# Graph and slice attention: `W_fx` behind the slice sums, edge sums cleared from another queue, 832 edge steps

## The chip, the cores and the metric

The program runs on one core of a Trainium2 chip. The metric is the device time of one execution in microseconds (us); the time before is the median of three runs.

## The reference

The input is `x` (6250 nodes of 256 features, float32) and 100,000 edges (`src`, `dst`), sorted by `dst`. The reference normalises rows and adds, in turn, a graph layer (sums of `xn[src]` by `dst`, then a linear map) together with four layers of linear attention and feed-forward; a mixture of experts; an edge attention with a linear attention beside it; and last the slice attention, which the change touches:

```python
fx_mid = (x @ W_fx + b_fx).reshape(B, N, H, D).transpose(0, 2, 1, 3)
x_mid = (x @ W_x + b_x).reshape(B, N, H, D).transpose(0, 2, 1, 3)
slice_weights = jax.nn.softmax((x_mid @ W_slice + b_slice) / temp, axis=-1)
slice_norm = slice_weights.sum(axis=2)
slice_token = jnp.einsum('bhnc,bhng->bhgc', fx_mid, slice_weights)
slice_token = slice_token / (slice_norm[..., None] + 1e-05)
```

with 8 heads of 64 features and 64 slices (8 x 64 = 512 columns). The tokens attend to each other, and each node takes its mix of them.

## The kernel before, in words

The node features `X` stay in SBUF as 50 tiles of 125 rows, worked on as 25 pairs. Each stage is a `phase`: a barrier of all engines, then one program per engine (SP, GpSimd, VectorE, ScalarE, TensorE), tied by semaphores that are cleared at its start. Most loops over pairs are hardware loops of two pairs a turn (`pairs`, L59), with the first and last pairs written out. `hold` is a wait followed by an increment of an unused semaphore.

**Prelude** (`prelude`, the first large stage). SP loads edges and `X`, stores the edge tiles to DRAM, then stores each of five chunks of normalised `X` to `xn_d` as ScalarE finishes it (L1057), then three lists of 896 step numbers, 4 bytes an element (L1060), then clears two DRAM tensors `edges.acc` of 6400 x 257 floats from a row of zeros, one packet of 1028 bytes per row (L1062). Behind them it waits for GpSimd's 14 gathers and stores `src_steps` (L1065). The stage ends when the lists and `src_steps` have landed; the clearing is waited for by GpSimd in the next stage, before its first scatter-add into `edges.acc` (`move`). ScalarE normalises chunk by chunk (L1163), each behind VectorE's statistics. VectorE turns the gathered indices into the tables `step_src` and `step_rel`.

An edge step is one tile of 128 edges against one tile of 125 nodes; the prelude lists them by counting, from the sorted `dst`, how many tiles end before each step. `STEPS` of them (L969), 16 to a loop turn, drive two stages of the edge attention: **scores** (`edge_scores`: GpSimd gathers 128 rows of 2080 bytes per step, VectorE multiplies and reduces them, SP stores parts of them) and **edge sum** (`edge_sum`: SP loads four steps at a time, GpSimd multiplies by the weights, TensorE sums by a one-hot, VectorE adds to `acc`). The mixer's stages walk over 850 steps of the same lists with counts of their own.

**Slice stage** (`slice_assign`, phase `slassign`). For pair `p`: VectorE normalises two tiles into `h` (L219), two pairs ahead. TensorE transposes them into `psT` (L229), ScalarE copies them to `hT` (L241), and TensorE multiplies `hT` by `Wxs` into `lp` and by `Wfx` into `fp` (both L2621), one pair ahead. VectorE adds the bias (L2546), takes the row maxima (L2548) and subtracts them (L2550); ScalarE takes the exponentials (L2594); VectorE sums and inverts (L2563, L2565); GpSimd divides into `W` (L2581) and adds `W` to `norms` (L2586). ScalarE copies `fp` to `fx` (L2600), and TensorE adds the products of `fx` and `W`, four of 128 x 128 per tile, to the bank `tk` (L2634), which a matmul by zeros has cleared (L2613). At the end VectorE copies `tk` to `tokens` (L2570), and `slice_mix` begins. A float32 matmul appears as two matmul records.

## Time and profile before

| | |
|---|---|
| time, median of 3 runs (lowest to highest) | 6590.13 us (6588.39 to 6597.60) |
| the profiled execution's own time | 6609.53 us |
| its span, from the first instruction to the last | 6607.8 us |
| mean granted TensorE clock | 0.928 of full speed |
| instructions | 122,715 |
| prelude and the constants before it | 0 to 165.2 us |
| scores | about 4122 to 5236 us |
| edge sum | about 5326 to 6028 us |
| slice stage | 6181 to 6450 us |

The profile is of one execution. PE is TensorE's matmul and PEld its weight load, DVE is VectorE, ACT is ScalarE, POOL is GpSimd and SPq is SP's queue of DMA issues. Times in a timeline count from the start of the span. Idle time stands in brackets before the instruction that ended it, with what released it; "PEq L47" there is the barrier at the start of a stage. The DMA share is the mean busy share of the 16 DMA engines as summed from their packets; it can pass 1 where packets overlap.

### The profile page before, as it was taken

The numbers are of one execution on the slowest core, as the hardware profiler recorded it, in microseconds if no ns is written. First come the engines' busy times: TensorE is split into PE (matmuls) and PEld (weight loads), VectorE is DVE, ScalarE is ACT, GpSimd is POOL, SyncE is SP. The second block draws the span as 40 slices with busy tenths as digits, with TensorE's granted clock in tenths as the row PEclk, the third lists the DMA queues.
The fourth block names the chain that finished last, engine by engine and source line by source line (L and its number), as shares of the span: only waits on it lengthen the run. The fifth ranks groups of instructions, "written<-read, shape, count | busy, mean of one in ns | idle before, by whom it ended". The sixth has DMA issues, their size and how long they took to land. (4 is left out here: it accounts for less than half of the span.)

```text
span 6607.8 us, 122715 instructions
## 1 busy us (share of the span) xinstructions
PE 5443.4 (82%) x24338; PEld 4142.6 (63%) x24339; DVE 3958.2 (60%) x11964; ACT 2228.2 (34%) x5602; POOL 3133.7 (47%) x2825
## 2 busy tenths in 40 slices
PE   0779998899979999899968978777777568888797
PEld 0668887788868887688856767444444333335556
DVE  3656665556645665444464434777777777777563
ACT  1435555455545555444413321222222110001221
POOL 0415443344415444255540000777777468888442
PEclk9989999899989999899989989888887689999898
DMA  9636664466626665466650011999999745551001
GB/s 175 123 87 116 120 122 92 91 123 117 120 66 121 118 119 101 86 129 126 111 156 14 0 35 62 306 311 314 311 312 313 208 132 166 167 167 63 7 0 44
DMA packets 607437, 883.39 MB, mean 134 GB/s; under 512 B 76226, under 2 KB 479952, under 8 KB 607172
## 3 DMA queue, kind: packets, MB, share of 16 engines
q1 hardware_dynamic: 416612, 543.23, 27.2%
q0 software_dynamic: 190688, 338.64, 26.2%
q8 instruction: 48, 0.79, 0.0%
q14 instruction: 89, 0.73, 0.0%
HBM read 589.34 MB, written 292.30 MB: 133 GB/s over the span
## 5 line engine op out<-in xcount | busy, mean ns | idle before, releaser
L1467 POOL DMA_INDIRECT edge_sums<-both_e_comb,both_e_sidx x600 | 958.3, 1597 | 1315.3 <-ACT both_e_comb L1515 752.1
L2049 POOL DMA_INDIRECT scores_rows<-kv_d,scores_idx x848 | 834.2, 984 | 914.7 <-ACT scores_idx L1221 646.5
L2099 PE MATMUL scores_qe_ps<-Q,scores_hotT 125*128 x1696 | 726.1, 519 | 278.7 <-DVE scores_prod L2112 252.2
L1263 POOL TENSOR_TENSOR sum_wr<-sum_rows,MK_SC 128x264 f32<-128x264 f32 x848 | 602.5, 722 | 190.5 <-DMA sum_rows<-v_steps_d 105.0
L1276 PE MATMUL sum_sums_ps<-sum_wr,sum_hot 128*125 128x264 f32 x1696 | 550.7, 422 | 149.4 <-POOL sum_wr L1263 131.5
L2099 PEld LDWEIGHTS scores_qe_ps<-Q,scores_hotT 125*128 125x128 f32 x1696 | 328.0, 241 | 481.8 <-issue 462.7
L769 PE MATMUL both_hid_ps<-both_hbT,m_W 128*128 128x250 f32 x2400 | 613.8, 378 | 6.6 <-ACT both_hbT L667 6.6
L791 PE MATMUL both_ff_ps<-m_W,both_gelu 128*125 128x256 f32 x2400 | 616.4, 379 | 0.4
L1276 PEld LDWEIGHTS sum_sums_ps<-sum_wr,sum_hot 128*125 128x125 f32 x1696 | 250.8, 186 | 449.1 <-POOL sum_wr L1263 358.8
L1467 POOL DMA_INDIRECT edge_sums<-last_e_comb,last_e_sidx x200 | 317.9, 1589 | 361.2 <-ACT last_e_comb L1515 168.9
L2112 DVE TENSOR_TENSOR scores_prod<-scores_rows,scores_qe_ps 128x256 f32<-128x256 f32 x848 | 356.0, 420 | 173.8 <-DMA scores_rows<-kv_d,scores_idx 145.2
L791 PEld LDWEIGHTS both_ff_ps<-m_W,both_gelu 128*125 128x125 f32 x2400 | 425.5, 187 | 53.5 <-ACT both_gelu L691 1.6
L769 PEld LDWEIGHTS both_hid_ps<-both_hbT,m_W 128*128 128x128 f32 x2400 | 425.9, 192 | 43.7 <-ACT both_hbT L667 8.5
L2069 ACT COPY scores_hotT<-scores_turned_ps 125x128 f32<-125x128 f32 x848 | 225.7, 266 | 652.7 <-PE scores_qe_ps L2099 643.1
L1289 DVE TENSOR_TENSOR acc<-acc,sum_sums_ps 125x264 f32 x848 | 362.4, 427 | 135.8 <-PE sum_sums_ps L1276 90.0
L1506 PE MATMUL both_e_bank_ps<-both_e_rows,both_e_many 125*128 125x257 f32 x1200 | 366.9, 387 | 36.6 <-ACT both_e_many L1499 36.6
L561 DVE TENSOR_TENSOR X<-X,both_att_ps 125x512 f32 (+1 forms) x75 | 51.6, 688 | 526.8 <-PE both_att_ps L781 526.8
L691 ACT ACTIVATE both_gelu<-both_hid_ps,m_b 128x250 f32<-128x250 f32 x600 | 281.7, 469 | 220.3 <-PE both_hid_ps L769 220.3
L2118 DVE TENSOR_REDUCE scores_part<-scores_prod 128x8 f32<-128x256 f32 x848 | 349.7, 412 | 0.1
L1515 ACT COPY both_e_comb<-both_e_bank_ps 128x257 f32<-128x257 f32 x600 | 224.6, 374 | 310.8 <-PE both_e_bank_ps L1506 302.6
L2086 PE MATMUL scores_turned_ps<-ident,scores_hot 128*125 128x128 f32 x850 | 291.5, 343 | 9.8 <-DVE scores_hot L1214 9.6
L241 ACT COPY comb_hT<-comb_psT_ps 128x250 f32<-128x250 f32 x50 | 15.9, 371 | 790.0 <-PE comb_psT_ps L229 790.0
(620 smaller groups left out, 11225.7 us busy)
## 6 DMA issues: line engine op xcount, KB each, us to landing
v_steps_d<-scores_rows SPq DMA_DIRECT2D x212, 528.0 KB
sum_rows<-v_steps_d SPq DMA_DIRECT2D x212, 528.0 KB, 3.5
both_e_rows<-xn_d SPq DMA_DIRECT2D x600, 128.0 KB, 3.8
both_e_srow<-src_steps SPq DMA_DIRECT2D x75, 512.0 KB, 6.3
last_e_rows<-xn_d SPq DMA_DIRECT2D x200, 128.0 KB, 5.5
both_qin<-q_d SPq DMA_DIRECT2D x75, 250.0 KB
q_d<-both_q SPq DMA_DIRECT2D x75, 250.0 KB
scores_rows<-kv_d,scores_idx POOLq DMA_INDIRECT x848, 5.8
```

What stands on the lines that cost most here:

```text
L769: last = pe.matmul(hid[:, n % 2, 0:PT], M["W1"][:, c, n * 128:(n + 1) * 128], hbT[:, b, c, :], start=(c == 0), stop=(c == HALVES - 1))
L791: last = pe.matmul(bank_ff[0:TP, 0, t * D:(t + 1) * D], gelu[:, n, t * TP:(t + 1) * TP], M["W2"][:, n, :], start=(n == 0), stop=(n == bloc ...
L1263: pool.tensor_tensor(heads(wr[:, slot, :]), heads(rows[:, u // LOAD, u % LOAD, :]), w.unsqueeze(2).to_broadcast([EP, H1, HEAD + 1]), ALU.m ...
L1276: pe.matmul(sums[0:TP, slot, 0:VW], hot[:, u, :], wr[:, slot, :], start=True, stop=True).then_inc(s["summed"], 1)
L1289: v.tensor_tensor(a, a, sums[0:TP, u % SUM_SLOTS, 0:VW], ALU.add).then_inc(s["added"], 1)
L1467: pool.indirect_dma_start(self.acc[u % REPLICAS], bass.IndirectOffsetOnAxis(ap=self.sidx[:, b, u:u + 1], axis=0), self.comb[:, b % self.de ...
L1506: pe.matmul(self.bank[:, 0, 0:D + 1], self.many[:], self.rows[0:TP, u, :], start=True, stop=True).then_inc(s["e_mm"], 1)
L2049: pool.indirect_dma_start(rows[:, u, :], None, kv_d, bass.IndirectOffsetOnAxis(ap=idx[:, u // 4, u % 4:u % 4 + 1], axis=0)).then_inc(ring[ ...
L2086: pe.transpose(turned[0:TP, u % 2, 0:EP], hot[:, u % UNROLL, :], G["ident"][:]).then_inc(s["hot_turned"], 1)
L2099: pe.matmul(qe[:, u % 4, 0:D], hotT[:, u % 2, :], tile_of(Q, n[u % 4]), start=True, stop=True).then_inc(s["q_ps"], 1)
L2112: v.tensor_tensor(prod[:, u % 2, :], rows[:, u, 0:D], qe[:, u % 4, 0:D], ALU.mult).then_inc(s["prod"], 1)
L2118: v.tensor_reduce(part[:, u % 4, :], prod[:, u % 2, :].rearrange("p (h e) -> p h e", e=HEAD), X_AXIS, ALU.add).then_inc(s["part"], 1)
```

## The change

Three things change. In the prelude, the clearing of `edges.acc` goes from SP's queue to ScalarE's: it is issued after the second chunk of `X`, from a tile `blank` of 10 x 257 zeros per partition that GpSimd clears, in packets of 10,280 bytes, 640 for each tensor. ScalarE waits for both at the end of the stage. `STEPS` goes from 848 to 832.

In the slice stage `x @ W_fx` is no longer made per node. TensorE sums the products of the normalised rows `h` and the slice weights `W` over all nodes into two banks `met` (256 x 512 numbers), and `W_fx` is applied once at the end: two copies to SBUF, one by VectorE and one by ScalarE, and eight products of 128 columns into `tk`. `h` gets four slots instead of two, `lp` four banks. TensorE's projection runs two pairs ahead of the sums. ScalarE copies `hT` of a pair directly ahead of that pair's exponentials, no longer one pair earlier. All loops of the stage are written out over the 25 pairs (`all_pairs`), and GpSimd's `hold`s become plain waits.

The diff, cut to its core:

```diff
+
+def all_pairs(eng, main, ahead=None, early=None):
+
+    if early:
+        early(0)
+        early(1)
+    if ahead:
+        ahead(0)
+    for p in range(PAIRS):
+        if early and p + 2 < PAIRS:
+            early(p + 2)
+        if ahead and p + 1 < PAIRS:
+            ahead(p + 1)
+        main(p)
...
-STEPS = 848
+STEPS = 832
...
+CLEAR_ROWS = 10
...
+    sems = dict(pad=0, load=0, table=0, stepd=0, ps=0, iota=0, steps=0, turned=0, link=0, blank=0, diag=0, listed=0,
...
+        blank = sb("blank", [128, CLEAR_ROWS * (D + 1)])
...
+            pool.memset(blank[:], 0.0).then_inc(s["blank"], 1)
             pool.wait_ge(s["table"], 32)
             pool.wait_ge(s["steps"], 1)
...
                 sp.dma_start(dst.rearrange("k p -> p k"), src[:], allow_slow_non_contiguous=True).then_inc(s["stepd"], 16)
-            for a in edges.acc:
-                sp.dma_start(a.rearrange("(p r) c -> p r c", p=128),
-                             G["zeros"][:].unsqueeze(1).to_broadcast([128, ACC_ROWS // 128, D + 1])).then_inc(edges.cleared, 16)
             sp.wait_ge(gathered, 16 * 2 * STEP_BLOCKS)
             sp.dma_start(G["src_steps"].rearrange("(k p) e -> p k e", p=128), got["src"][:]).then_inc(s["stepd"], 16)
             sp.wait_ge(s["stepd"], 64)
...
+                if n == 1:
+                    act.wait_ge(s["blank"], 1)
+                    for a in edges.acc:
+                        act.dma_start(a.rearrange("(p k r) c -> p k (r c)", p=128, r=CLEAR_ROWS),
+                                      blank[:].unsqueeze(1).to_broadcast([128, ACC_ROWS // 128 // CLEAR_ROWS, CLEAR_ROWS * (D + 1)])
+                                      ).then_inc(edges.cleared, 16)
             act.wait_ge(s["var"], LOADS + 1)
             act.activation(std[:], std[:], ACT.Sqrt).then_inc(s["std"], 1)
+            act.wait_ge(edges.cleared, 16 * REPLICAS)
...
+SLOTS_H = 4
...
-    sems = dict(load=0, lg_ps=0, lg_read=2, fx_ps=4, fx_sb=2, m=0, z=0, sub=0, exp=0, w=4, norm=1, sliced=2, init=0,
-                done=0, **hT_sems())
+    sems = dict(load=0, lg_ps=0, lg_read=0, m=0, z=0, sub=0, exp=0, w=0, norm=0, sliced=0, init=0, met=0, met_sb=0, done=0,
+                **hT_sems())
...
         Wfx = sb("Wfx", [128, HALVES, SI])
-        h, hT = sb("h", [TP, 2, 2, D]), sb("hT", [128, 2, HALVES, PT])
+        h, hT = sb("h", [TP, SLOTS_H, 2, D]), sb("hT", [128, 2, HALVES, PT])
         lg = sb("lg", [TP, 2, 2, SI])
-        fx = sb("fx", [TP, 2, 2, SI])
         m, z = sb("m", [TP, 2, 2, SH]), sb("z", [TP, 2, 2, SH])
-        psT, lp, fp, tk = ps("psT"), ps("lp", 2), ps("fp", 2), ps("tk")
+        met_sb = sb("met", [128, HALVES, SI])
+        psT, lp, met, tk = ps("psT"), ps("lp", 4), ps("met", HALVES), ps("tk")
...
-            def logits(p, b):
+            def logits(p):
                 for t in range(2):
-                    q, x = 2 * p + t, lg[:, b, t, :]
+                    q, x, mx = 2 * p + t, lg[:, p % 2, t, :], m[:, p % 2, t, :]
                     v.wait_ge(s["lg_ps"], q + 1)
-                    v.wait_ge(s["w"], q + 1)
-                    v.tensor_tensor(x, lp[0:TP, t, :], bxs[:], ALU.add).then_inc(s["lg_read"], 1)
-                    v.wait_ge(s["lg_read"], q + 3)
-                    v.tensor_reduce(m[:, b, t, :], heads(x), X_AXIS, ALU.max).then_inc(s["m"], 1)
+                    if p > 1:
+                        v.wait_ge(s["w"], q - 3)
+                    v.tensor_tensor(x, lp[0:TP, q % 4, :], bxs[:], ALU.add).then_inc(s["lg_read"], 1)
+                    v.wait_ge(s["lg_read"], q + 1)
+                    v.tensor_reduce(mx, heads(x), X_AXIS, ALU.max).then_inc(s["m"], 1)
                     v.wait_ge(s["m"], q + 1)
-                    v.tensor_tensor(heads(x), heads(x), m[:, b, t, :].unsqueeze(2).to_broadcast([TP, SH, SG]),
+                    v.tensor_tensor(heads(x), heads(x), mx.unsqueeze(2).to_broadcast([TP, SH, SG]),
                                     ALU.subtract).then_inc(s["sub"], 1)
 
-            def early(p, b):
-                normalise_pair(v, G, s, h, p, b)
-                if isinstance(p, int) and p == 1:
-                    logits(0, 0)
-
-            def main(p, b):
-
+            def early(p):
+                if p >= SLOTS_H:
+                    v.wait_ge(s["sliced"], p - SLOTS_H + 1)
+                normalise_pair(v, G, s, h, p, p % SLOTS_H)
+                if p == 1:
+                    logits(0)
...
+            def main(p):
                 for t in range(2):
-                    v.wait_ge(s["exp"], 2 * p + t + 1)
-                    v.wait_ge(s["w"], 2 * p + t + 1)
-                    v.tensor_reduce(z[:, b, t, :], heads(lg[:, b, t, :]), X_AXIS, ALU.add).then_inc(s["z"], 1)
-                    v.wait_ge(s["z"], 4 * p + 1 + 2 * t)
-                    v.reciprocal(z[:, b, t, :], z[:, b, t, :]).then_inc(s["z"], 1)
-                if not isinstance(p, int) or p + 1 < PAIRS:
-                    logits(p + 1, 1 - b)
-            pairs(v, main, early=early)
+                    q, zq = 2 * p + t, z[:, p % 2, t, :]
+                    v.wait_ge(s["exp"], q + 1)
+                    if p > 1:
+                        v.wait_ge(s["w"], q - 3)
+                    v.tensor_reduce(zq, heads(lg[:, p % 2, t, :]), X_AXIS, ALU.add).then_inc(s["z"], 1)
+                    v.wait_ge(s["z"], 2 * q + 1)
+                    v.reciprocal(zq, zq).then_inc(s["z"], 1)
+                if p + 1 < PAIRS:
+                    logits(p + 1)
+            all_pairs(v, main, early=early)
+            v.wait_ge(s["met"], 1)
+            v.tensor_copy(met_sb[:, 0, :], met[:, 0, :]).then_inc(s["met_sb"], 1)
             v.wait_ge(s["done"], 1)
             v.tensor_copy(tokens[:], tk[:, 0, :].rearrange("p (j g) -> p j g", j=SJ))
...
+            def divide(p):
                 for t in range(2):
                     q = 2 * p + t
-                    hold(pool, s["z"], 4 * p + 2 + 2 * t)
-                    wq = tile_of(W, q)
-                    pool.tensor_tensor(wq.rearrange("p (h g) -> p h g", g=SG),
-                                       lg[:, b, t, :].rearrange("p (h g) -> p h g", g=SG),
-                                       z[:, b, t, :].unsqueeze(2).to_broadcast([TP, SH, SG]), ALU.mult).then_inc(s["w"], 1)
-                    hold(pool, s["w"], q + 5)
-                    hold(pool, s["norm"], q + 1)
-                    pool.tensor_tensor(norms[:], norms[:], wq, ALU.add).then_inc(s["norm"], 1)
-            pairs(pool, divide)
+                    pool.wait_ge(s["z"], 2 * q + 2)
+                    pool.tensor_tensor(W[:, q, :].rearrange("p (h g) -> p h g", g=SG),
+                                       lg[:, p % 2, t, :].rearrange("p (h g) -> p h g", g=SG),
+                                       z[:, p % 2, t, :].unsqueeze(2).to_broadcast([TP, SH, SG]), ALU.mult).then_inc(s["w"], 1)
+                    pool.wait_ge(s["w"], q + 1)
+                    if q:
+                        pool.wait_ge(s["norm"], q)
+                    pool.tensor_tensor(norms[:], norms[:], W[:, q, :], ALU.add).then_inc(s["norm"], 1)
+            all_pairs(pool, divide)
...
-            def exponentials(p, b):
+            def exponentials(p):
                 for t in range(2):
                     act.wait_ge(s["sub"], 2 * p + t + 1)
-                    act.activation(lg[:, b, t, :], lg[:, b, t, :], ACT.Exp).then_inc(s["exp"], 1)
-
-            def main(p, b):
-                for t in range(2):
-                    act.wait_ge(s["fx_ps"], 2 * p + t + 5)
-                    act.wait_ge(s["sliced"], p + 1)
-                    act.copy(fx[:, b, t, :], fp[0:TP, t, :]).then_inc(s["fx_sb"], 1)
-                if not isinstance(p, int) or p + 1 < PAIRS:
-                    exponentials(p + 1, 1 - b)
-
-            def ahead(p, b):
-                affine_evacuate(act, s, psT, hT, None, None, p, b, (s["fx_ps"], 2 * p + 2))
-                if isinstance(p, int) and p == 0:
-                    exponentials(0, 0)
-            pairs(act, main, ahead)
+                    act.activation(lg[:, p % 2, t, :], lg[:, p % 2, t, :], ACT.Exp).then_inc(s["exp"], 1)
+
+            def main(p):
+                affine_evacuate(act, s, psT, hT, None, None, p, p % 2, (s["lg_ps"], max(2 * p - 2, 0)))
+                exponentials(p)
+            all_pairs(act, main)
+            act.wait_ge(s["met"], 1)
+            act.copy(met_sb[:, 1, :], met[:, 1, :]).then_inc(s["met_sb"], 1)
...
             pe.wait_ge(s["load"], 16)
-            pe.matmul(tk[:, 0, :], G["zeros"][:, 0:128], Wxs[:, 0, :], start=True, stop=False, skip_group_check=True)
-
-            def project(p, b):
+
+            def ahead(p):
+                turn_pair(pe, G, s, h, psT, p, p % SLOTS_H)
                 pe.wait_ge(s["hT_ready"], p + 2)
-                for bank, w, free, ready in ((lp, Wxs, "lg_read", "lg_ps"), (fp, Wfx, "fx_sb", "fx_ps")):
-                    for t in range(2):
-                        pe.wait_ge(s[free], 2 * p + t + 1)
-                        for c in range(HALVES):
-                            mm = pe.matmul(bank[0:TP, t, :], hT[:, b, c, t * TP:(t + 1) * TP], w[:, c, :],
-                                           start=(c == 0), stop=(c == 1))
-                        mm.then_inc(s[ready], 1)
-
-            def ahead(p, b):
-                turn_pair(pe, G, s, h, psT, p, b)
-                project(p, b)
-
-            def sums(p, b):
-                pe.wait_ge(s["w"], 2 * p + 6)
-                pe.wait_ge(s["fx_sb"], 2 * p + 4)
                 for t in range(2):
-                    for j in range(SJ):
-                        mm = pe.matmul(tk[:, 0, j * 128:(j + 1) * 128], fx[:, b, t, j * 128:(j + 1) * 128],
-                                       W[:, bass.ds(2 * p + t, 1), j * 128:(j + 1) * 128].rearrange("p a g -> p (a g)"),
-                                       start=False, stop=(isinstance(p, int) and t == 1), skip_group_check=True)
+                    q = 2 * p + t
+                    if p > 1:
+                        pe.wait_ge(s["lg_read"], q - 3)
+                    for c in range(HALVES):
+                        mm = pe.matmul(lp[0:TP, q % 4, :], hT[:, p % 2, c, t * TP:(t + 1) * TP], Wxs[:, c, :],
+                                       start=(c == 0), stop=(c == 1))
+                    mm.then_inc(s["lg_ps"], 1)
+
+            def sums(p):
+                pe.wait_ge(s["w"], 2 * p + 2)
+                for t in range(2):
+                    for c in range(HALVES):
+                        mm = pe.matmul(met[:, c, :], h[:, p % SLOTS_H, t, c * 128:(c + 1) * 128], W[:, 2 * p + t, :],
+                                       start=(p + t == 0), stop=(p + t == PAIRS), skip_group_check=True)
                 mm.then_inc(s["sliced"], 1)
-            pairs(pe, sums, ahead)
-            pe.wait_ge(s["sliced"], PAIRS + 2)
-            pe.sem_inc(s["done"], 1)
+            ahead(0)
+            ahead(1)
+            for p in range(PAIRS):
+                if p + 2 < PAIRS:
+                    ahead(p + 2)
+                sums(p)
+            pe.wait_ge(s["sliced"], PAIRS)
+            pe.sem_inc(s["met"], 1)
+            pe.wait_ge(s["met_sb"], 2)
+            for j in range(SJ):
+                cols = slice(j * 128, (j + 1) * 128)
+                for c in range(HALVES):
+                    mm = pe.matmul(tk[:, 0, cols], Wfx[:, c, cols], met_sb[:, c, cols], start=(c == 0), stop=(c == 1))
+            mm.then_inc(s["done"], 1)
```

## Rows read from the trace of the kernel before

**Rows 1.** The page's busy time by engine: us, share of the span, instructions.

```profile
PE 5443.4 (82%) x24338; PEld 4142.6 (63%) x24339; DVE 3958.2 (60%) x11964; ACT 2228.2 (34%) x5602; POOL 3133.7 (47%) x2825
```

**Rows 2.** Timeline, first stage: start us, us, engine, line, operation, [idle before, releaser].

```profile
51.18 0.21 ACT L1160 ACTIVATE pre_std<-pre_std 125x10 f32<-125x10 f32 x1 [2.60 <-DVE pre_std L1090]
...
79.49 36.63 SPq L1062 DMA_DIRECT2D edge_sums<-zeros  x2
...
116.17 34.04 SPq L1065 DMA_DIRECT2D src_steps<-pre_got_src  x1
...
165.32 0.06 DVE L1421 MEMSET first_e_rows<- 128x2 f32 x1 [82.83 <-PEq L47]
```

**Rows 3.** Issue of the clearing transfers on SP: ns min/median/max, first and last start.

```profile
L1062 SPq DMA_DIRECT2D edge_sums<-zeros x2: 743/18292/35842, 79.5 to 80.3; - x2
```

**Rows 4.** Windows: stretch, length, each engine's busy us, TensorE clock, DMA share, GB/s.

```profile
48.60:79.50 30.90, 3.25 (x14) 2.85 (x14) 28.27 (x109) 15.82 (x34) 13.44 (x14) 1.00 0.80 229
79.50:91.00 11.50, 0.00 (x0) 0.00 (x0) 2.81 (x6) 0.12 (x1) 0.00 (x0) 1.00 1.22 40
91.00:157.00 66.00, 0.00 (x0) 0.00 (x0) 0.00 (x0) 0.00 (x0) 0.00 (x0) 1.00 1.11 191
...
158.00:160.00 2.00, 0.00 (x0) 0.00 (x0) 0.00 (x0) 0.00 (x0) 0.00 (x0) 1.00 0.76 148
```

**Rows 5.** DMA queues, 371 to 375 us, while 4 KB weight rows are loaded.

```profile
DMA packets 810, 1.53 MB, mean 383 GB/s; under 512 B 16, under 2 KB 576, under 8 KB 810
```

**Rows 6.** Windows of line 2112 (scores): stretch, length, busy us (products), clock, DMA.

```profile
4400.00:4800.00 400.00, 130.57 (x311) 0.81 0.97 313
...
5199.50:5232.40 32.90, 7.17 (x17) 0.57 0.87 193
```

**Rows 7.** Window of line 1263 (edge sum), the same columns.

```profile
5330.00:6018.00 688.00, 602.26 (x848) 0.99 0.52 165
```

**Rows 8.** Timeline of TensorE in the slice stage, one pair in steady state.

```profile
6414.37 3.69 PE L2621 MATMUL slassign_lp_ps<-sl_Wxs,slassign_hT 128*125 128x512 f32 x8 [0.89 <-ACT slassign_hT L241]
6417.90 3.60 PE L2621 MATMUL slassign_fp_ps<-slassign_Wfx,slassign_hT 128*125 128x512 f32 x8
6421.34 1.95 PE L2634 MATMUL slassign_tk_ps<-sl_W,slassign_fx 125*128 x16
6423.12 0.59 PE L229 MATMUL slassign_psT_ps<-ident,slassign_h 125*128 125x125 f32 x4
6424.60 3.69 PE L2621 MATMUL slassign_lp_ps<-sl_Wxs,slassign_hT 128*125 128x512 f32 x8 [0.89 <-ACT slassign_hT L241]
```

**Rows 9.** Timeline of VectorE and ScalarE, the same pair.

```profile
6416.39 0.69 DVE L2546 TENSOR_TENSOR slassign_lg<-slassign_lp_ps,sl_bxs 125x512 f32<-125x512 f32 x1 [3.76 <-PE slassign_lp_ps L2621]
...
6420.49 0.73 DVE L219 TENSOR_SCALAR slassign_h<-X,rstd,shift 125x256 f32<-125x256 f32 x2
...
6422.65 0.20 DVE L2565 RECIPROCAL slassign_z<-slassign_z 125x8 f32<-125x8 f32 x1
...
6420.61 0.63 ACT L2594 ACTIVATE slassign_lg<-slassign_lg 125x512 f32<-125x512 f32 x1 [1.42 <-DVE slassign_lg L2550]
...
6423.83 0.64 ACT L241 COPY slassign_hT<-slassign_psT_ps 128x250 f32<-128x250 f32 x2 [2.60 <-PE slassign_psT_ps L229]
```

**Rows 10.** Timeline, VectorE and GpSimd at an early pair.

```profile
6202.77 1.26 POOL L2586 TENSOR_TENSOR sl_norms<-sl_norms,sl_W 125x512 f32<-125x512 f32 x1 [0.34 <-POOL sl_W L2581]
...
6203.06 1.52 DVE L2550 TENSOR_TENSOR slassign_lg<-slassign_lg,slassign_m 125x512 f32<-125x512 f32 x1
```

**Rows 11.** Timeline of TensorE at the end of the slice stage.

```profile
6434.82 3.69 PE L2621 MATMUL slassign_lp_ps<-sl_Wxs,slassign_hT 128*125 128x512 f32 x8 [0.89 <-ACT slassign_hT L241]
...
6445.68 3.17 PE L2634 MATMUL slassign_tk_ps<-sl_W,slassign_fx 125*128 125x128 f32 x16 [1.94 <-POOL sl_W L2581]
...
6450.51 2.04 PE L2730 MATMUL slmix_p_ps<-sl_norms,ones 125*128 125x512 f32 x2 [1.66 <-PEq L47]
```

**Rows 12.** Timeline of TensorE at the start of the slice stage.

```profile
6184.91 2.08 PE L2613 MATMUL slassign_tk_ps<-sl_Wxs,zeros 128*128 128x512 f32 x2 [7.33 <-DMA slassign_Wfx<-in_L_ffn_W_fx_dram]
```

More of the change, by code:

```diff
@@ L1001, in prelude @@
     cuts = (slice(0, SPRAY), slice(SPRAY, TP))
-    sems = dict(pad=0, load=0, table=0, stepd=0, ps=0, iota=0, steps=0, turned=0, link=0, diag=0, listed=0,
+    sems = dict(pad=0, load=0, table=0, stepd=0, ps=0, iota=0, steps=0, turned=0, link=0, blank=0, diag=0, listed=0,
                 var=0, std=0, moved=0, norm=0, **{f"x{n}": 0 for n in range(LOADS)})
@@ L2574, in _ @@
             pool.wait_ge(s["init"], 1)
-            def divide(p, b):
+            def divide(p):
                 for t in range(2):
                     q = 2 * p + t
-                    hold(pool, s["z"], 4 * p + 2 + 2 * t)
-                    wq = tile_of(W, q)
-                    pool.tensor_tensor(wq.rearrange("p (h g) -> p h g", g=SG),
-                                       lg[:, b, t, :].rearrange("p (h g) -> p h g", g=SG),
-                                       z[:, b, t, :].unsqueeze(2).to_broadcast([TP, SH, SG]), ALU.mult).then_inc(s["w"], 1)
-                    hold(pool, s["w"], q + 5)
-                    hold(pool, s["norm"], q + 1)
-                    pool.tensor_tensor(norms[:], norms[:], wq, ALU.add).then_inc(s["norm"], 1)
```

## The prediction

> **What bounds the kernel now.** No single engine does: TensorE is busy for 82% of the span and the others for 34 to 60% [rows 1], so I read the three places that the diff touches, each by the wait that ends last there.
>
> The first stage, by its timeline: the two transfers that clear `edges.acc` keep SP issuing for 36.6 us, the one behind them (`src_steps`) is stuck in issue until 150.2 us, and the next stage begins at 165.3, with VectorE idle for 82.8 us [rows 2]. The first clearing transfer issues in 0.74 us, the second takes 35.8 [rows 3]: the queue is full, and everything behind waits. The windows show the 16 DMA engines saturated to the end (share 1.11), but at 191 GB/s [rows 4]. So the stage ends when the DMA work does.
>
> The scores stage (848 steps), by its windows: 1.29 us per step (400/311) with the DMA share at 0.97 and 313 GB/s. Only the last 17 products come 1.94 us apart (32.9/17), at 193 GB/s [rows 6]. The reference has 782 edge tiles and 49 node borders, so 831 real steps: the last 17 of 848 are padding, whose 128 indices all name one row.
>
> The edge sum, by its window: GpSimd's 848 products fill the stage, 688/848 = 0.811 us apart [rows 7].
>
> The slice stage, by TensorE's timeline of one pair: project 3.53 (start to start), second projection 3.44, token sums 1.78, transposes and the wait for `hT` 1.48, together 10.23 us [rows 8]. TensorE waits only 0.9 us in it, while VectorE waits 3.8 for the first projection [rows 9]. TensorE bounds it, 24 such periods from first to last projection.
>
> **The change, part by part.**
>
> Clearing. 13.16 MB (2 x 6425 KB) leave SP's queue and are issued by ScalarE behind the second chunk, at 48.6 us (its idle 2.6 us starts there [rows 2]). The two issues cost at most 0.74 us each [rows 3] and fit in that idle time; if they didn't, the third chunk's norms would come that much later. The 1280 packets of 10,280 bytes don't fill the queue that took 6400 in one go. `blank` is a memset of 2570 columns on GpSimd, which then waits for the step lists in any case: nothing. On SP, `src_steps` is no longer behind the clearing. ScalarE's new wait for `cleared` has nothing behind it; only the stage's end waits for it.
>
> As the engines are saturated, I add up their work from 48.6 on. What is done today up to 79.5 is 0.80 x 30.9 = 24.7 us, the 4-byte writes of the step lists take 11.5 (share 1.22 at 40 GB/s) [rows 4], `src_steps` (0.46 MB at 229 GB/s) 2.0. The clearing with 10 KB packets is nowhere in the trace. Its bounds: at 191 GB/s as now, 68.9 us [rows 4]; at the 383 GB/s of 4 KB rows [rows 5], 34.4. I take 34.4, since the packet size is nearest. End of the DMA work: 48.6 + 24.7 + 11.5 + 2.0 + 34.4 = 121.2; today the engines are still busy (0.76) from 158 to 160 [rows 4] and the next stage begins at 165.3, so 5.5 us after the work's end: 126.7. **Gain 38 us**; bounds 4 (at 191) and 50 (the 4-byte writes hidden under the clearing). The gathers share the engines and will land later; VectorE is done at 82.5 today (165.3 - 82.8), 44 us ahead of 126.7, and that covers them.
>
> The Trainium skill speaks against this: "DMA: Bandwidth & Descriptors", section "Why small descriptors are slow (HBM only)", gives a packet a fixed overhead of about 3 beats of 32 bytes. Estimated from that page, a 1028-byte packet takes 36 beats and a 10,280-byte one 325, so the rate would only rise from 191 to 212 GB/s, and the gain would be near 11 us. The trace speaks for more [rows 4, 5], though its faster row is of reads; the first rival below stands near that case.
>
> 832 steps. All 16 that go are padding. Scores: 16 x 1.94 = **31 us**; lower bound 16 x 1.29 = 21, if the slow end is a drain and not padding [rows 6]. Edge sum: 16 x 0.811 = **13 us** [rows 7], each its four instructions on four engines and a quarter load included. The softmax between them works on tiles, not steps: nothing. The mixer's own 850 steps stay.
>
> Slice stage. Per pair TensorE loses the second projection (3.44) and the token sums (1.78), and gains `met`: 4 products of 512 columns in two passes each, the same eight matmuls as a projection, 3.44. Period: 3.53 + 3.44 + 1.48 = 8.45, 1.78 less [rows 8]. What could be late next: `hT` of pair p+2 now stands behind the exponentials of p+1 on ScalarE, and these behind VectorE's logits. With L the start of a projection: VectorE adds at L+2.02, ends its logits at L+6.12, ScalarE's second exponential ends at L+6.87 (6420.61 + 0.63 against 6414.37) [rows 9]. TensorE's transposes end at L+7.56. So ScalarE is free 0.7 us ahead, and the loop through VectorE alone would turn in 6.87 + 0.64 (`hT`) + 0.13 = 7.6: TensorE stays the bound. The two copies of `fx` that go from ScalarE came after `hT` and held nobody: their removal counts as nothing. Loss of cover: GpSimd's four operations per pair now crowd VectorE's two subtractions. Begun beside a `norms` addition, one took 1.52 us where an operation of that width takes 0.69 [rows 9, 10]. One such block per pair moves the logits' end by 0.83, which is 0.1 over the slack: I leave it out. 24 x 1.78 = 43 us.
>
> By the Trainium skill, "SBUF — State Buffer", section "Who interferes with whom", a VectorE instruction with two SBUF inputs contends with a reading GpSimd, and the later one blocks; if that hit both subtractions of each pair, the second rival would be the case; today's steady pairs show no such block.
>
> Head: the matmul that clears `tk` (2.08 us busy) goes [rows 12], and the first pairs wait on VectorE's logits instead: counted as 0. Tail, from the last projection to the next stage's first matmul: 15.7 today [rows 11]. New: `w` of the last pair is ready at L+10.9 as now; `met` 3.4, two copies side by side 0.8, 16 matmuls of 128 columns 2.0, or 3.2 as after an idle time [rows 8, 11], then 1.7 as now: 18.8 to 20. That costs 4. **Gain 39 us** (bounds 21, by the second rival, and 45, if the head gives 2 and the tail takes nothing). Written-out loops: pairs 22 to 24 are written out already, and the last two projections stand 10.22 apart (6424.60 to 6434.82) [rows 8, 11], as in the loop; nothing.
>
> **Sum.** 38 + 31 + 13 + 39 = 121 us. Against the profiled execution (span 6607.8, own time 6609.5): 6488.5. That execution is 19.4 us (0.3%) above the median, so the median goes from 6590.1 to **6469**.
>
> **Rivals.**
> 1. The clearing costs per byte what it does now; moving it only fills idle DMA time. For it: it is the only write of this row form in the trace. Against: [rows 5]. Gain 4 instead of 38: 6503. Chance 0.20.
> 2. VectorE becomes the slice stage's bound through GpSimd: both subtractions blocked for 0.8 us, period 7.6 + 1.6 = 9.2. Gain 24 x 1.03 - 4 = 21: 6487. Chance 0.12. For: [rows 10]; against: in steady state the six logit operations of a pair take 4.1 us, 0.68 each, so none is blocked [rows 9].
> 3. The slow end of the scores is a drain, and 832 steps have it too: 21 instead of 31: 6479. Chance 0.08.
> 4. Slower than before: the straight code of 25 pairs has to be fetched, and TensorE stands still for it. It decides from 4.8 us per pair (121/25), a 50% longer period; at 6 us per pair the time is 6619. Against: the written-out pairs at 10.22. Chance 0.02.
> 5. Better: the step lists' writes hide under the clearing: 6457. Chance 0.08.
>
> My forecast has 0.50. The change does what it says in every case.
>
> **Numbers.** About 0.2% (13 us) can be told from no change. The range 6435 to 6515 takes in rivals 1 to 3 and 5, rivals 1 and 3 together (6513), and 34 us below for a slice stage and a clearing at their best. Faster 0.97, same 0.01, slower 0.02.
>
> **What would show it.** Right: the second stage begins near 127 us; no SP issue over 5 us in the first stage; clearing packets at over 350 GB/s; one slow product at the end of scores; 832 in both groups; `lp` starts 8.4 to 8.6 apart with TensorE's wait for `hT` still 0.9; 19 to 20 us from the last `lp` to the mix. Wrong: a second stage that begins after 150; VectorE without idle time ahead of its logits; gaps named "issue" on TensorE between pairs.

## The result, and the profile after

The kernel after took **6476.2 us** (median of 4 runs, 6471.3 to 6481.2) against 6589.3 for the kernel before on the same chip: ratio 0.9826, 95% interval 0.9809 to 0.9843, 113 us less. Measured again later beside three experiments it was 6472.8 against 6591.8: ratio 0.9822, interval 0.9809 to 0.9835, 119 us less. Predicted were 121 less and 6469. The profiled execution of after has a span of 6469.6 us, 138 below the profiled one of before, which lay above its own median, as the prediction says.

The page: busy time by engine, then the queue of the moved clearing (packets, MB, share of the 16 engines over the span).

```profile
PE 5364.0 (83%) x23872; PEld 4080.4 (63%) x23873; DVE 3938.9 (61%) x11893; ACT 2198.1 (34%) x5533; POOL 3111.0 (48%) x2794
...
q10 hardware_dynamic: 1312, 13.16, 0.5%
```

TensorE's busy time fell by 79 us and its share rose by one point [rows 1]: of the 138 us between the two spans more than 40% were time in which it stood idle.

**First stage.** Timeline of after: ScalarE's queue and its first norm, SP's queue, GpSimd's first gather, VectorE.

```profile
43.89 0.60 ACT L1178 ACTIVATE X<-X,pre_shift,pre_rstd 125x256 f32<-125x256 f32 x1 [0.49 <-DVE pre_shift L1110]
43.93 0.68 ACTq L1183 DMA_DIRECT2D edge_sums<-pre_blank  x1
```

```profile
45.78 53.83 SPq L1075 DMA_DIRECT2D xn_d<-X  x10
99.66 1.89 SPq L1078 DMA_DIRECT2D step_node_d<-pre_nsi  x1
...
103.98 0.93 SPq L1080 DMA_DIRECT2D src_steps<-pre_got_src  x1
120.60 0.38 SPq L513 DMA_DIRECT2D m_Wqk<-in_L_mix_Wk_dram  x1
```

```profile
60.16 1.18 POOL L1049 DMA_INDIRECT pre_got_src<-src_tiles,pre_esi  x1 [51.54 <-DMA dst_tiles<-pre_dst]
```

```profile
84.43 0.23 DVE L1159 CAST pre_gotf_src<-pre_got_src 128x128 f32<-128x128 int32 x1 [12.96 <-DMA pre_got_dst<-dst_tiles,pre_esi]
```

Windows of after (stretch, length, each engine's busy us, TensorE clock, DMA share, GB/s):

```profile
44.00:60.00 16.00, 0.00 (x0) 0.00 (x0) 15.17 (x57) 10.36 (x22) 0.00 (x0) 1.00 1.04 400
60.00:84.00 24.00, 0.00 (x0) 0.00 (x0) 11.05 (x39) 10.25 (x21) 13.45 (x14) 1.00 1.02 408
84.00:104.00 20.00, 3.25 (x14) 2.85 (x14) 9.56 (x36) 0.24 (x1) 0.00 (x0) 1.00 0.92 260
104.00:112.00 8.00, 0.00 (x0) 0.00 (x0) 0.00 (x0) 0.00 (x0) 0.00 (x0) 1.00 1.27 38
```

The second stage begins at 120.6 us instead of 165.2 [rows 2]. The two issues take 0.68 and 0.65 us, and come at 43.9, beside the first norm of the second chunk, not behind the last one at 48.6. From 44 to 84 us the DMA engines are full (share 1.02 to 1.04) at 400 to 408 GB/s, all traffic together, against 191 for the clearing alone [rows 4]. SP's saves of the rows now stand in issue until 99.6, the longest of them for 24.6 us, and the step lists' 4-byte writes come behind them: from 104 to 112 the share is 1.27 at 38 GB/s. GpSimd's gathers start at 60.2, 10 us later than before, since `dst_tiles` lands later, and VectorE waits 13 us for them; the step lists and `src_steps`, behind them on SP, end last.

**Scores and edge sum.** Here the groups of two lines (ns min/median/max, first and last start):

```profile
L2134 DVE TENSOR_TENSOR scores_prod<-scores_rows,scores_qe_ps x832: 405/421/423, 4090.3 to 5151.8; 128x256 f32<-128x256 f32 x167
```

```profile
L1285 POOL TENSOR_TENSOR sum_wr<-sum_rows,MK_SC x832: 621/628/1134, 5249.2 to 5924.0; 128x264 f32<-128x264 f32 x167
```

Scores take 1061.5 us from the first product to the last (1100.3 before, 4131.6 to 5231.9), the edge sum 674.8 against 687.4 (5330.2 to 6017.6): 39 and 13 us less.

**Slice stage.** TensorE's timeline, its first pairs, and then a pair in steady state; among it VectorE's two subtractions, and GpSimd's second product and second `norms` addition of the pair before it.

```profile
6091.71 5.31 PE L2644 MATMUL slassign_lp_ps<-sl_Wxs,slassign_hT 128*125 128x512 f32 x8 [0.73 <-ACT slassign_hT L256]
...
6100.77 5.39 PE L2644 MATMUL slassign_lp_ps<-sl_Wxs,slassign_hT 128*125 128x512 f32 x8 [3.32 <-ACT slassign_hT L256]
...
6109.72 6.54 PE L2644 MATMUL slassign_lp_ps<-sl_Wxs,slassign_hT 128*125 128x512 f32 x8 [3.13 <-ACT slassign_hT L256]
```

```profile
6256.96 3.60 PE L2652 MATMUL slassign_met_ps<-sl_W,slassign_h 125*128 125x512 f32 x8
...
6260.40 0.59 PE L244 MATMUL slassign_psT_ps<-ident,slassign_h 125*128 125x125 f32 x4
...
6261.71 3.70 PE L2644 MATMUL slassign_lp_ps<-sl_Wxs,slassign_hT 128*125 128x512 f32 x8 [0.73 <-ACT slassign_hT L256]
...
6264.60 1.04 POOL L2609 TENSOR_TENSOR sl_W<-slassign_lg,slassign_z 125x512 f32<-125x512 f32 x1
...
6265.18 1.01 DVE L2574 TENSOR_TENSOR slassign_lg<-slassign_lg,slassign_m 125x512 f32<-125x512 f32 x1
...
6265.72 1.60 POOL L2615 TENSOR_TENSOR sl_norms<-sl_norms,sl_W 125x512 f32<-125x512 f32 x1
...
6267.55 0.69 DVE L2574 TENSOR_TENSOR slassign_lg<-slassign_lg,slassign_m 125x512 f32<-125x512 f32 x1
...
6270.00 3.70 PE L2644 MATMUL slassign_lp_ps<-sl_Wxs,slassign_hT 128*125 128x512 f32 x8 [0.73 <-ACT slassign_hT L256]
```

```profile
6310.27 2.05 PE L2667 MATMUL slassign_tk_ps<-slassign_met,slassign_Wfx 128*128 128x128 f32 x16 [0.87 <-DVE slassign_met L2597]
6313.87 1.10 PE L2758 MATMUL slmix_p_ps<-sl_norms,ones 125*128 125x512 f32 x2 [1.55 <-PEq L47]
```

The period is 8.29 us (6261.71 to 6270.00), against 10.23 [rows 8]: projection 3.54, `met` 3.44, transposes and the wait for `hT` 1.31. The first three periods are 9.06, 8.95 and 11.13, though the first two hold no `met`. One subtraction of the pair takes 1.01 us, the other 0.69. The long one begins at 6265.18, while GpSimd's product runs (6264.60 to 6265.64), and ends 0.55 us behind it; the `norms` addition that begins beside it takes 1.60 us, against 1.27 for the other one of the pair. From the last projection (6294.86, twenty-one periods behind 6120.85) to the next stage's first matmul are 19.0 us.

### The profile page after: what moved, and what is told of

It reads as the page before. It is cut to its first block and busy times, and to the rows that moved or that the text cites. A ratio compares the mean times of both kernels' runs of the same rounds, so it can differ in the third digit from the quotient of the medians.

```text
span 6469.6 us, 120068 instructions
## 1 busy us (share of the span) xinstructions
PE 5364.0 (83%) x23872; PEld 4080.4 (63%) x23873; DVE 3938.9 (61%) x11893; ACT 2198.1 (34%) x5533; POOL 3111.0 (48%) x2794
## 3 DMA queue, kind: packets, MB, share of 16 engines
q10 hardware_dynamic: 1312, 13.16, 0.5%
## 5 line engine op out<-in xcount | busy, mean ns | idle before, releaser
L2071 POOL DMA_INDIRECT scores_rows<-kv_d,scores_idx x832 | 813.4, 978 | 907.4 <-ACT scores_idx L1243 654.7
L2121 PE MATMUL scores_qe_ps<-Q,scores_hotT 125*128 x1664 | 702.4, 513 | 272.9 <-DVE scores_prod L2134 236.5
```

The lines of the kernel that those rows point to most:

```text
L2071: pool.indirect_dma_start(rows[:, u, :], None, kv_d, bass.IndirectOffsetOnAxis(ap=idx[:, u // 4, u % 4:u % 4 + 1], axis=0)).then_inc(ring[ ...
L2121: pe.matmul(qe[:, u % 4, 0:D], hotT[:, u % 2, :], tile_of(Q, n[u % 4]), start=True, stop=True).then_inc(s["q_ps"], 1)
```

## The experiments

Twelve kernels ran, in three groups of four; each group has its own runs of the kernel before beside it, and each gain is against those. The second stage's beginning is SP's first load of that stage, in the profile of each kernel.

**1 to 4: each part alone, on the kernel before.**

```
e1   -STEPS = 848
     +STEPS = 832
```


> The kernel before with 832 steps and nothing else. Theory: all 16 steps that go are padding and each costs its 1.94 us in scores and 0.811 us in the edge sum: 44 us less (scores 31, edge sum 13). Rival: the slow end of the scores is a drain that every count of steps has: 34 us less, and the last 16 products of the shorter stage still stand 1.9 us apart. The two profiles read so far, before and after, differ by 39 + 13 in these two stages; if that difference is the steps' own, 51 us less.

6564.8 us against 6606.3: ratio 0.9936, interval 0.9922 to 0.9949, **41 us less**. Scores take 1064.5 us from the first product to the last. Over all runs, the five profiles with 848 steps and the old padding give 1092.7 to 1100.3 (mean 1097.3), the eight with 832 steps 1061.5 to 1066.4 (mean 1064.1). So the steps are worth 33 us there, and the 39 of the first two profiles held about 6 us of scatter. The edge sum is 12.7 us shorter, from 682.2 to 669.5 between its first and last matmul.

```
e2   SP:       -for a in edges.acc: sp.dma_start(... zeros ...)
     ScalarE:  +if n == 1: wait(blank); act.dma_start(... blank, 10 rows ...)
     end:      +act.wait_ge(edges.cleared, 16 * REPLICAS)
```


> The kernel before with the clearing alone moved to ScalarE's queue in packets of 10,280 bytes. Theory: 38 us less by my sum, 45 by the two profiles (the second stage began at 120.6 us in place of 165.3); clearing at over 400 GB/s. Rival: part of that comes from the other two parts of the change or from chance: under 30 us less.

6568.9 us: ratio 0.9940, interval 0.9927 to 0.9954, **37 us less**. The second stage begins at 127.8; it does at 165.2, 169.4, 171.0 and 169.0 (mean 168.6) in the four kernels with the old clearing, and at 120.6, 123.4, 123.9 and 122.6 (mean 122.6) in those with the whole change. So the stage itself gives 41 here and 46 there. That is one profile here, and kernels with the same first stage begin the second up to 6 us apart; the 37 us of the kernel's time have an interval of 30 to 48.

```
e3   only slice_assign, all_pairs and SLOTS_H as in after:
     -fx = h Wfx for each tile; tk += fx W
     +met += h W for each tile; tk = met Wfx once
```


> The kernel before with the new slice stage alone. Theory: 24 pairs by 1.78 to 1.94 us less, 3 to 4 for the tail, 2 back at the head: 39 to 42 us less; steady period 8.29 us, the first three projections at the lower clock level. Rival (the stage's neighbours pay for it, or the clock of the stage falls): under 30 us less.

6566.4 us: ratio 0.9935, interval 0.9922 to 0.9949, **40 us less**. From the first projection to the first weight load of `slmix_Wv` are 241.8 us, 241.6 in after, 281.4 before. The three parts alone add up to 118.6 us, the whole change gives 113 and 119. Each of these gains has an interval of about 9 us to either side, so the parts touch one another by less than can be told here.

```
e4   -v.memset(rows["src"][:], NODES)
     +pool.iota(rows["src"][:], [[1, ROW_TILES], [1, EP]], base=0,
     +          channel_multiplier=1)
```


> The kernel before, 848 steps, but the indices that fill the unused places of the edge table are made different rows (partition + tile + place, 0 to 245) in place of one row; a padding step still adds nothing, since its destination matches no node. Theory: the last 17 products of scores are slow because their 128 indices name one row: they come 1.28 us apart instead of 1.94 and the kernel is 11 us faster. Rival (a drain at the end of the stage): no change, 0 us.

6594.4 us: ratio 0.9983, interval 0.9974 to 0.9992, **12 us less**, 11 expected. Windows of the products at the end of scores, first e4, then e1 (stretch, length, busy us (products), clock, DMA share, GB/s):

```profile
5187.00:5219.70 32.70, 10.40 (x26) 0.81 0.91 288
```

```profile
5169.00:5202.00 33.00, 10.98 (x27) 0.89 0.94 308
```

Before, 17 products took the last 32.9 us, at 193 GB/s [rows 6]. With different rows 26 fit in 32.7 us at 288 GB/s, and with 832 steps 27 in 33 us. So the end was slow because 128 indices named one row; there is no drain to speak of, and rival 3 falls.

**5 to 7: what makes the clearing cheap.**

```
e5   as e2, but from G["zeros"], a.rearrange("(p r) c -> p r c", p=128)
e6   as before, on SP, but from blank, "(p k r) c -> p k (r c)", r=10
e7   after, and behind its clearing on the same queue
     +extra = two DRAM tensors of ACC_ROWS x 257, written from blank
```


> The kernel before with the clearing moved to ScalarE's queue behind the second chunk, but in its old packets of 1028 bytes from the zeros row. If the packet size made the gain: the DMA work stays what it was, the clearing runs at about 191 GB/s, ScalarE stands some 36 us in the second issue, and the second stage begins at 160 us or later (165 to 183 in the kernels with the old clearing): 4 us less, between 10 less and 10 more. If the place made it: the second stage begins near 125 and the kernel is 38 us faster.

> The kernel before with the clearing left at its old place on SP, behind the step lists, but in packets of 10,280 bytes. If the packet size made the gain: 13.16 MB at 400 GB/s take 33 us in place of 69, so 30 to 36 us less, and no clearing issue over 5 us. If the place made it: 0 to 5 us less.

> The kernel after, which writes 13.16 MB more zeros, to two tensors that nothing reads, right behind the clearing on the same queue. If the first stage ends when the DMA engines' work does, and work of this kind costs what the trace of after shows (410 GB/s with the engines full): the second stage begins 32 us later than in after (120.6 to 127.8 there and in the kernel with the clearing alone), near 153 to 160. If the end is set by something else (the step lists' writes and their order on SP) and the engines have room: under 10 us later.

e5: ratio 0.9978, interval 0.9968 to 0.9987, **14 us less**; the second stage begins at 146.0. e6: ratio 0.9958, interval 0.9943 to 0.9973, **29 us less**; it begins at 129.8, in a profiled execution that is 11 us below its median. e7: ratio 0.9867, interval 0.9851 to 0.9882, 86 us less where the whole change gives 119 in the third group; it begins at 157.2, 35 us later than after's mean. Queues in the stretch from 36 to 165 us (packets, MB, share of 16 engines), e5 and then e2:

```profile
q10 hardware_dynamic: 12832, 13.16, 48.0%
```

```profile
q10 hardware_dynamic: 1312, 13.16, 24.5%
```

Timeline of e5's issues on ScalarE's queue, and windows of e5 and e6:

```profile
44.82 34.51 ACTq L1164 DMA_DIRECT2D edge_sums<-zeros  x1
```

```profile
60.00:84.00 24.00, 0.00 (x0) 0.00 (x0) 4.34 (x15) 4.13 (x9) 8.88 (x10) 1.00 1.08 268
```

```profile
112.00:118.00 6.00, 0.00 (x0) 0.00 (x0) 0.00 (x0) 0.00 (x0) 0.00 (x0) 1.00 1.02 428
```

The same 13.16 MB take 48.0% of 129 us, so 62 us, of the 16 engines' time in small packets and 24.5%, so 32 us, in large ones. At the old place, with nothing beside it, the large form runs at 428 GB/s where the small one ran at 191. And e7's second 13.16 MB cost 35 us more. That is the packet size, and by itself (e6) it gives 39 of the 41 to 46 us at the stage's end, and 29 of the 37 in the kernel's time (interval 18 to 38).

But e5 misses what I expected of it: small packets at the new place begin the second stage 23 us sooner, where I had 4, although ScalarE stood 34.5 us in its second issue. Two things are seen in the traces. The engines, at a share of 0.80 from 48.6 to 79.5 before [rows 4], are at 1.08 from 60 to 84, so idle time is filled; that was in my sum. And the small packets took 62 us of the engines' time beside the saves and loads of rows, where alone they took about 76 (an estimate: the prediction's 68.9 us at the share of 1.11 [rows 4]); that was not. The two effects, place and packet size, overlap: 23 and 39 apart, 41 to 46 together. What lets small packets of this kind run cheaper in company wasn't tried.

**8: the step lists first.**

```
e8   SP: the three 4-byte transfers moved ahead of the loop that saves xn_d
```


> The kernel after with the three step lists (4-byte writes) issued on SP ahead of the saves of the rows, where the clearing runs, in place of behind them. If what they take is work that the engines must do in any order: the second stage begins where it does in after, 120 to 128. If they can hide beside the clearing (my fifth rival): it begins 8 to 15 us sooner, at 107 to 113, and the kernel is that much faster than after.

Ratio 0.9798, interval 0.9785 to 0.9812, 133 us less, against 118.6 for the sum of the parts. Timeline of SP:

```profile
46.22 0.39 SPq L1073 DMA_DIRECT2D step_node_d<-pre_nsi  x1
46.65 8.83 SPq L1073 DMA_DIRECT2D step_edge_d<-pre_esi  x1
55.52 19.20 SPq L1073 DMA_DIRECT2D step_row_d<-pre_rowi  x1
74.76 30.84 SPq L1078 DMA_DIRECT2D xn_d<-X  x10
105.64 2.27 SPq L1080 DMA_DIRECT2D src_steps<-pre_got_src  x1
117.10 0.39 SPq L513 DMA_DIRECT2D m_Wqk<-in_L_mix_Wk_dram  x1
```

The second stage begins at 117.1, 5.5 us sooner than after's mean, so neither the 0 of the one theory nor the 8 to 15 of the other. The lists still hold SP for 28 us (46.2 to 74.8), but beside the clearing; now the saves end last, at 105.6. In the kernel's time the gap to the 118.6 is 14 us, more than the stage shows; the intervals, 124 to 142 here and 109 to 126 for after in the third group, overlap.

**9 to 12: the slice stage, and after itself.**

The kernel after, unchanged:

> The kernel after, unchanged, beside the next three on one chip. By the three parts alone (41.4 + 37.3 + 39.9 = 118.6 us) it is 119 us faster than the kernel before; by the first pair of medians 113. The second stage begins at 118 to 128 us.

118.6 expected, 119.0 measured (first section). The second stage begins at 123.4.

```
e10  GpSimd: -pool.tensor_tensor(norms[:], norms[:], W[:, q, :], ALU.add)
```


> The kernel after without the 50 additions of `norms` on GpSimd in the slice stage (the sums of the slice weights are left at zero, so what is divided by them is not computed). Theory (TensorE sets the period and GpSimd's reads only lengthen one subtraction of VectorE's by 0.3 us, inside its slack): that subtraction falls from 1.00 to 0.69 us, the period stays 8.29 and the time stays within 3 us of after. Rival (the contention is paid for, my second rival): the period falls by 0.3 us or more and the kernel is 7 us or more faster than after.

This kernel leaves the sums of the slice weights at zero. 6469.6 us against after's 6472.8 beside it: 3 us, inside the scatter of either (6466 to 6475 and 6467 to 6484). The timeline of TensorE and VectorE:

```profile
6202.44 3.70 PE L2640 MATMUL slassign_lp_ps<-sl_Wxs,slassign_hT 128*125 128x512 f32 x8 [0.73 <-ACT slassign_hT L256]
...
6210.73 3.70 PE L2640 MATMUL slassign_lp_ps<-sl_Wxs,slassign_hT 128*125 128x512 f32 x8 [0.73 <-ACT slassign_hT L256]
```

```profile
6205.91 0.69 DVE L2574 TENSOR_TENSOR slassign_lg<-slassign_lg,slassign_m 125x512 f32<-125x512 f32 x1
...
6207.96 0.69 DVE L2574 TENSOR_TENSOR slassign_lg<-slassign_lg,slassign_m 125x512 f32<-125x512 f32 x1
```

Both subtractions take 0.69 us and the period is still 8.29: the contention is there in after, and costs nothing. Without the additions GpSimd's second product also comes sooner, and has ended ahead of the subtraction that it met in after.

```
e11  TensorE: turn(p + 2); sums(p); project(p + 2)   (was turn, project, sums)
     ScalarE: all_pairs(act, exponentials, evacuate) (hT of p + 1 first)
     GpSimd:  both products of a pair, then both norms additions
```


> The kernel after with the slice stage's order changed: TensorE turns pair p+2, then does `met` of pair p, then projects p+2, so that the 0.73 us wait for `hT` lies under `met`; ScalarE evacuates the turned pair ahead of the exponentials; GpSimd does both products of a pair before both `norms` additions. Theory (TensorE's order is the bound): period 3.54 + 3.44 + 0.59 = 7.6 us, 0.7 less, 16 us faster than after. Rival (the chain through logits, exponential, sum and product to `met` is the bound then): period 7.9 or more, under 10 us faster.

6450.4 us: ratio 0.9786, interval 0.9772 to 0.9799; 22 us below after beside it, more than the 16 expected. Timeline of TensorE, and of VectorE and GpSimd:

```profile
6202.38 3.60 PE L2647 MATMUL slassign_lp_ps<-sl_Wxs,slassign_hT 128*125 128x512 f32 x8
6205.81 0.59 PE L244 MATMUL slassign_psT_ps<-ident,slassign_h 125*128 125x125 f32 x4
6206.26 3.70 PE L2655 MATMUL slassign_met_ps<-sl_W,slassign_h 125*128 125x512 f32 x8
6209.80 2.74 PE L2647 MATMUL slassign_lp_ps<-sl_Wxs,slassign_hT 128*125 128x512 f32 x6
```

```profile
6198.79 1.77 DVE L2574 TENSOR_TENSOR slassign_lg<-slassign_lg,slassign_m 125x512 f32<-125x512 f32 x1
6200.48 0.68 DVE L2570 TENSOR_TENSOR slassign_lg<-slassign_lp_ps,sl_bxs 125x512 f32<-125x512 f32 x1
```

```profile
6198.75 2.95 POOL L2617 TENSOR_TENSOR sl_norms<-sl_norms,sl_W 125x512 f32<-125x512 f32 x2
```

The period is 7.42 (3.43 + 0.45 + 3.54): no wait is left on TensorE, and the transposes cost 0.45 from start to start, not the 0.59 of their busy time that I had put in. 24 x 0.87 = 21 us. VectorE has no idle time left either, and one of its subtractions takes 1.77 us, begun 0.04 us behind the first of GpSimd's two additions. Here the contention would probably be the next thing to pay for; that wasn't tried. e11 changes the order on three engines at once, and no run parts their shares.

```
e12  e8 and e11 together
```


> Both candidates together: the order of e11 and the step lists first as in e8. If they add up and e8's 3.5 us at the stage (117.1 against 120.6) are typical: 4 to 12 us faster than e11. If the first stage is bound by the engines' work in any order: within 3 us of e11.

6441.8 us: ratio 0.9770, interval 0.9756 to 0.9783, 150 us below before and **the fastest of all**. That is 8.6 us below e11 by the medians; the two intervals overlap, but the second stage begins 6.3 us sooner (116.35 against 122.61).

## Why the prediction was right, and where its steps missed

**The whole.** 121 us were forecast, 113 and 119 measured, 118.6 as the sum of three parts run apart. No rival came true as it was priced. Of the signs that were named for being right, two missed: an SP issue in the first stage takes 24.6 us, where none was to pass 5 (a save of rows, which stands behind the clearing; the prediction left those out), and `lp` starts come 8.29 apart with a wait of 0.73.

**Clearing, 38 us.** Mechanism right; alone it gave 37 in the kernel's time and 41 to 46 at the second stage's beginning. The 8 us above the forecast at the stage's beginning have two sources that can be named, 3 us each. The large packets took 32 us of the engines' time (24.5% of 129) where 34.4 were put in from a row of reads. And the profile that the sum started from began the second stage at 165.3, the earliest of four (mean 168.6). The issues also came sooner, at 43.9 and not 48.6 (the queue doesn't wait for the norms ahead of it on ScalarE to end, which run to 48.9), but from 43.9 to 48.6 the engines were full before as well (share 1.03), so that by itself moves no end. The later gathers found cover, as said. The last thing to end is what the prediction named as its fifth rival's matter, the step lists.

The rule of the Trainium skill against it ("DMA: Bandwidth & Descriptors", section "Why small descriptors are slow (HBM only)"), a fixed overhead of about 3 beats per packet, gave, as an estimate from its figures, 212 GB/s for the large packets. The traces have 418 to 428 for them alone (e6), and 62 us of engine time against 32. Page and measurement differ, and the measurement decides: for this write the packet size weighs far more than the rule has it.

**Rival 1** fell, and its price was wrong too: it put 4 us on a clearing that costs per byte what it did before. e5 has that case, small packets at the new place, and gives 23 at the stage and 14 in time. The step that failed is adding the new transfer's 68.9 us, taken from a stretch where it ran alone, to the work of others. In company it took 62 us at shares of 1.08 to 1.11, so about 56 us of full engines (an estimate); that is 13 of the 19 us between 4 and 23, and 3 more are the early start of the second stage in the first profile.

**Rival 5** (12 us) came to about half: e8 and e12 begin the second stage 6 us sooner, and e12 is 8.6 us below e11 in time.

**832 steps, 44 us.** Scores 31 forecast, 33 measured; edge sum 13 and 12.7. The padding's price of 1.94 us, read from 17 products, was that of one row gathered 128 times, as e4 shows.

**Slice stage, 39 us.** 40 alone, 41.6 between the first two profiles. Inside, two misses cancel. The period was 8.29 and not 8.45, since the wait for `hT` is 0.73 and not the 0.9 of before [rows 8]. The head was counted as 0. In after the first three periods are 29.1 us, 4.3 more than three steady ones; before, the first period was 11.06 (6188.54 to 6199.60), 0.8 more than a steady one. So the head costs 3.5. TensorE waits 3.3 and 3.1 us for `hT` ahead of the second and third projection, since `hT` stands behind the exponentials on ScalarE. And the first three projections last 5.3 to 6.5 us where 3.70 is the steady value. The third has a granted clock of 0.50, the lower of TensorE's two levels, from 6110 to 6113, and of 0.59 from 6113 to 6116; in e9, the same kernel, it has 1.00 and takes 3.70 behind the same wait, and there the three periods are only 1.3 above steady ones. So 3 us of the head change from one execution to another. The tail cost 3.3 (forecast 4), and the product that cleared `tk` gave 1.8 back. Together: 24 x 1.94 - 3.5 - 3.3 + 1.8 = 41.6. TensorE is the bound, as said.

**Rival 2** (period 9.2) fell: in steady state one subtraction of the two is blocked, by 0.3 us, and not both by 0.8, and e10 shows that the stage doesn't pay for it. By the Trainium skill ("SBUF — State Buffer", section "Who interferes with whom") a VectorE instruction with two SBUF inputs contends with a reading GpSimd; the trace agrees, most plainly in e11 (1.77 us for an operation of 0.69). In after it is a product of GpSimd, and not a `norms` addition, that blocks the subtraction.

**Rival 4** fell: 21 written-out periods in a row are 8.29 each.

## What to carry to other kernels

- Where a stage ends with the DMA engines full, read GB/s beside their share: 191 at a share of 1.11 was a form of transfer that could be made twice as cheap, wherever it stood. The price of a transfer that ran alone isn't its price in company, so bound it from both kinds of stretch.
- Look at what padding points to: 128 indices of one row made each padding step of scores cost half again as much as a real one.
- When an engine's period is shortened, look for its last wait and put independent work between the producer's start and that wait: turning, then `met`, then projecting, with `hT` ahead of the exponentials, gave 22 us for no work saved.

## What the runs showed that I had not expected

The same work took 4 us longer in after for no reason of its own. The weight folding in front of the projections is untouched, and in both kernels TensorE had stood still for 22 us ahead of it. Windows over the same 50 products, before and after:

```profile
3876.00:3899.00 23.00, 8.29 (x50) 7.14 (x50) 7.99 (x32) 0.20 (x1) 0.00 (x0) 0.77 0.18 47
```

```profile
3829.00:3856.00 27.00, 12.28 (x50) 10.82 (x50) 7.79 (x31) 0.20 (x1) 0.00 (x0) 0.56 0.16 41
```

Busy time is 8.3 us at a mean granted clock of 0.77 in the one, 12.3 at 0.56 in the other: the clock rose at another point of the same work. Start to start it is 22.8 us and 26.8 us; the other profiles have 22.5 to 22.8, but for 24.0 in e11 and 26.7 in e7. Before, the stretch is at 0.50 up to 3885, for its first 9 us, and after up to 3848, for its first 19. This is one way in which time gained early in a kernel (46 us at the second stage) isn't all there at its end, and in which one profile differs from another by a few us. It wasn't tried what sets the moment.
